# Summing a token's six expert rows: seven terms on TensorE, or three additions on VectorE and four terms on TensorE

### What is the reference?

```python
x = x + _layernorm(attn(_layernorm(x)))                # x2 in the kernel
h = _layernorm(x)
routed_out = sum over the token's 6 experts of weight * expert(h)
shared_out = silu(g) * u @ shared_down.T
x = x + _layernorm(routed_out + shared_out)
```

### What was edited?

VectorE waits for a tile's load, adds the rows 3 to 5 of each token to the rows 0 to 2 in place, and signals `paired`. TensorE waits for `paired` instead of the load and sums four terms: the shared row and the three pair sums. VectorE's order within a group becomes: two pair additions, the statistics of the group before, two pair additions, the result of the group two before.

```diff
         def _(pe):
             for n in range(NT):
                 g, t = n // GT, n % GT
-                pe.wait_ge(loaded[n % WIDE], 16 * (n // WIDE + 1))
+                pe.wait_ge(s["paired"], n + 1)
                 if g >= 4 and t == 0:
                     pe.wait_ge(s["norm"], g - 3)
                 nc.tensor.matmul(total[g % 4][:, t], c["ident"][:], tok["shared"][:, n, :], start=True, stop=False)
-                for k in range(TOPK):
+                for k in range(TOPK // 2):
                     last = nc.tensor.matmul(total[g % 4][:, t], c["ident"][:], yg[:, n % WIDE, k, :], start=False,
-                                            stop=(k == TOPK - 1))
+                                            stop=(k == TOPK // 2 - 1))
                 last.then_inc(s["summed"], 1)
...
-            for g in range(NG):
-                stats(g)
-                if g:
-                    nbias(g - 1)
-                    result(g - 1)
-            nbias(NG - 1)
-            result(NG - 1)
+            def pair(n):
+
+                dve.wait_ge(loaded[n % WIDE], 16 * (n // WIDE + 1))
+                nc.vector.tensor_tensor(yg[:, n % WIDE, 0:TOPK // 2, :], yg[:, n % WIDE, 0:TOPK // 2, :],
+                                        yg[:, n % WIDE, TOPK // 2:TOPK, :], ALU.add).then_inc(s["paired"], 1)
+
+            for g in range(NG + 2):
+                if g < NG:
+                    pair(GT * g)
+                    pair(GT * g + 1)
+                if 1 <= g < NG + 1:
+                    stats(g - 1)
+                if g < NG:
+                    pair(GT * g + 2)
+                    pair(GT * g + 3)
+                if g >= 2:
+                    nbias(g - 2)
+                    result(g - 2)
```

More of the change, by code:

```diff
@@ L1744, in combine @@
     WIDE = 4
-    names = "summed stats mean_var var rstd nbias norm result"
+    names = "paired summed stats mean_var var rstd nbias norm result"
     y_of = y_rows[0:B * T * SLOTS, :].rearrange("(n p k) h -> n p k h", p=128, k=SLOTS)
```

### Where does the old version spend its time?

One profiled execution on the slowest core, in us unless ns is written; L12 is line 12 of the kernel. 1 busy time (PEld: TensorE's weight loads), 2 busy tenths in 40 slices (PEclk: granted clock), 3 DMA queues, 4 the chain that ended last, 5 costly groups with the idle time before them and its releaser, 6 DMA issues. The chain is left out here.

```text
span 1624.7 us, 42612 instructions
## 1 busy us (share of the span) xinstructions
PE 1345.7 (83%) x11434; PEld 1070.9 (66%) x11435; DVE 1063.8 (65%) x4365; ACT 824.3 (51%) x2286; POOL 502.0 (31%) x520
## 2 busy tenths in 40 slices
PE   3767999999999999746776830799999999999797
PEld 3636777777777777624544510688888888888686
DVE  2335888888888888667888742466666666666022
ACT  3537788887888888423242200354555545455011
POOL 6200000000000000016677775344444444444000
PEclk9977999999999999868887865799999999999899
DMA  4212443444434435313232332566566655664685
GB/s 145 83 29 73 137 159 123 160 137 128 166 123 151 147 123 171 111 52 109 86 118 104 108 111 86 169 181 179 180 186 181 181 179 179 183 181 140 240 300 192
DMA packets 141013, 235.39 MB, mean 145 GB/s; under 512 B 38690, under 2 KB 98724, under 8 KB 140836
## 3 DMA queue, kind: packets, MB, share of 16 engines
q1 hardware_dynamic: 84192, 140.00, 27.1%
q0 software_dynamic: 20352, 57.37, 9.7%
q10 hardware_dynamic: 36420, 37.44, 8.5%
HBM read 109.29 MB, written 125.44 MB: 144 GB/s over the span
## 5 line engine op out<-in xcount | busy, mean ns | idle before, releaser
L1572 POOL DMA_INDIRECT y_rows<-p_y,p_to x228 | 218.7, 959 | 263.8 <-ACT p_y L1731 226.0
L1622 PE MATMUL p_y<-p_w,p_hT 88*128 x912 | 235.5, 380 | 0.0
L1366 POOL DMA_INDIRECT x_rows<-row,scatter_to x192 | 189.1, 985 | 99.9 <-issue 56.5
L1705 ACT ACTIVATE p_th<-p_h 128x176 f32<-128x176 f32 x230 | 72.9, 317 | 289.4 <-DVE p_picked L1659 192.8
L766 POOL TENSOR_TENSOR small<-small,c_minus_half 128x1 f32<-128x1 f32 x32 | 30.4, 950 | 595.0 <-DVE small L867 595.0
L1604 PE MATMUL p_h<-p_w,p_xT 128*128 x920 | 191.1, 331 | 11.9 <-issue 5.2
L1675 DVE SCALAR_TENSOR_TENSOR p_h<-p_th,p_h 128x176 f32<-128x176 f32 x230 | 77.7, 338 | 144.7 <-ACT p_th L1705 144.5
L1622 PEld LDWEIGHTS p_y<-p_w,p_hT 88*128 88x128 f32 x912 | 155.5, 191 | 12.4
L1604 PEld LDWEIGHTS p_h<-p_w,p_xT 128*128 128x128 f32 x920 | 138.9, 191 | 37.3 <-issue 30.7
L780 DVE SCALAR_TENSOR_TENSOR acc<-xw,c_conv_w,acc 128x128 f32<-128x128 f32 x480 | 142.8, 347 | 26.1 <-ACT acc L667 21.6
L712 ACT ACTIVATE xbd<-xdt 32x128 f32<-32x128 f32 x512 | 156.5, 306 | 5.8 <-DVE xdt L814 0.2
(11 more groups left out here) (248 smaller groups left out, 2748.7 us busy)
## 6 DMA issues: line engine op xcount, KB each, us to landing
x_rows<-fill SPq DMA_DIRECT2D x64, 959.0 KB, 7.3
p_xe<-x_rows ACTq DMA_DIRECT2D x234, 137.0 KB
p_y<-y_rows SPq DMA_DIRECT2D x32, 768.0 KB, 5.7
p_w<-in_w SPq DMA_DIRECT2D x128, 176.0 KB
p_x<-in_x SPq DMA_DIRECT2D x16, 512.0 KB, 3.7
et<-cum_rows SPq DMA_DIRECT2D x128, 64.0 KB, 3.0
xin<-in_x SPq DMA_DIRECT2D x32, 128.0 KB, 2.1
out<-p_res ACTq DMA_DIRECT2D x8, 512.0 KB, 4.1
```

Source lines behind the costliest of these rows:

```text
L1366: nc.gpsimd.indirect_dma_start(tok["x_rows"], bass.IndirectOffsetOnAxis(ap=tok["scatter_to"][:, r, t, k:k + 1], axis=0), tok["row"][:, r, ...
L1572: pool.indirect_dma_start(y_rows, bass.IndirectOffsetOnAxis(ap=to[:, q], axis=0), ys[:, q], None)\
L1622: last = nc.tensor.matmul(ps_y[q % 2][:, 0:H], hT[:, q % 2, k * TILE:(k + 1) * TILE], w2[:, bass.ds(buffer, 1), k * H:(k + 1) * H].rearran ...
```

### How fast was the old version?

| what | before |
| --- | --- |
| time, median of 3 runs | 1625.85 us |
| time of the profiled execution | 1626.56 us |
| span of the profiled execution | 1624.7 us |
| mean granted TensorE clock over the span | 0.923 |
| first load of the last stage issued | 1508.6 us |
| first sum of the last stage starts | 1513.3 us |
| loads of the last stage, issue to landing, min / median / max | 4.1 / 5.7 / 9.4 us |

### Faster or slower?

Change in run time: -0.81%.

| kernel | time, median (lowest to highest) | ratio to before, 95% interval |
| --- | --- | --- |
| before | 1625.85 us (1625.42 to 1626.06), 3 runs | |
| after | 1614.24 us (1609.13 to 1614.29), 3 runs | 0.9919, 0.9889 to 0.9948 |

The change makes the kernel 11.6 us faster, 0.81%; the interval is 8.5 to 18.0 us. The profiled execution of after took 1614.29 us, with a span of 1612.4 us.

A forecast was written before the change was run, and what follows sets the result against it. TensorE bounds the last stage at 3.02 us per tile, afterwards transfers at 2.7 us: 10 us saved over 31 tiles, 1 us given back by the first addition, 1.3 us saved on the last sum. Forecast 1614 us, range 1604 to 1622 us.

The forecast's parts named there:

- That step of the prediction: Last stage: TensorE, busy 10.00 of 10 us, sets the pace at 3.02 us per tile of seven float32 terms.
- the 1.73 us per tile for four terms: TensorE, last stage: eight instructions of 0.216 us per tile, 6.9 us per group of four against 12.1 us.
- 10 us from the pace: Last stage: 31 tiles after the first, each 2.7 us instead of 3.02 us, save 10 us.
- 1 us lost to the first addition: Start of the last stage: the first pair addition on VectorE gives back 1 us of the saving.
- 1.3 us from the last sum: End of the last stage: TensorE's last sum is 1.3 us shorter.
- The next limit: Last stage's transfers: 3.67 MB per group at 340 GB/s, 10.8 us per group or 2.7 us per tile.
- The step that failed: Last stage's transfers: 305 and 291 GB/s at shares 0.89 and 0.87, so a full share gives about 340 GB/s.
- 0.92 us for an addition: VectorE, last stage: a pair addition over 768 columns, scaled from 1226 ns for 1024 columns; 3.7 us per group.
- 9.3 us for a group: VectorE, last stage: additions, statistics, result and its wait for ScalarE, under 12.1 us; if it ruled, the kernel near 1604 us.
- The tail: Behind the last sum, from 1612.55 us to the end before the change: order and length stay the same.
- The way to a slower kernel: Last stage: gaps drop TensorE's clock for good, 3.46 us per tile, kernel near 1640 us; chance of slower 0.04.

### Why was the prediction right, and where its reasons were off?

**What made the kernel faster.** TensorE was the engine that set the pace of the last stage, busy 10.00 of 10 us, and the change takes three of its seven terms per tile away. With three terms of zeros put back on TensorE and all else left as changed, the kernel took 1626.61 us beside 1624.52 us for the kernel before (ratio 1.0018, interval 1.0002 to 1.0033), and a tile 3.03 us, as before. With them back, the whole gain is gone. That step of the prediction, and the 1.73 us per tile for four terms, stood: in the changed kernel a tile's eight instructions follow each other in 0.43 + 1.29 us where the clock is full.

**The total.** 1614 us was forecast, 1614.24 measured. The terms of the prediction (10 us from the pace, 1 us lost to the first addition, 1.3 us from the last sum) give 10.3 us and so 1615.5 us; nothing in it stands for the other 1.5 us. In the profiled execution the stage itself gained 15.3 us, and the program ahead of the stage, which was not changed, happened to take 3.0 us more. So part of the agreement is luck. The first load of the stage came between 1501.1 and 1511.6 us over six kernels with the same program ahead of it, so a forecast of the whole time could not have been surer than some microseconds.

Two things, worth 6.2 us, stand behind the stage's larger gain, and a longer tail (below) took 1.1 us back. The pace became 2.58 us per tile and not 2.7: 3.7 us. And the first tile of before was no tile of 3.02 us: it took 5.5 us, at a granted clock that was still at its lower level.

```profile
1513.34 1.22 PE p_total L1776 x2
1514.56 4.30 PE p_total L1778 x12
```

So the 31 steps from the first sum to the last took 96.2 us before, and not 31 x 3.02 = 93.6, and 80.0 us after.

**The next limit was misnamed.** The prediction said that transfers at a full rate of 340 GB/s would set 2.7 us per tile; it named the four buffers and VectorE's stops beside them, but put no price on either. The pace was 80.04 us / 31 = 2.58 us, so the number was near; the reason was not. With eight load buffers in place of four the same kernel moved 415 to 421 GB/s for 50 us and took 1595.06 us, 86.3 us for the stage against 100.8. And without the additions on VectorE, still with four buffers and the same loads, the rate was 377 GB/s and the stage 90.8 us.

What limited the changed kernel was the round trip of its four buffers, 10.4 us on average from one load into a buffer to the next: the load 6.5 us, the wait of the landed rows for VectorE 0.4 us (2.25 us at most), and 3.5 us for the addition (0.96 us), TensorE's sum and the wait for it. So 2.4 loads were under way on average between the first landing and the last, 3.0 without the additions and 5.6 with eight buffers, and the rates over the same stretches rise with them: 335, 377 and 408 GB/s. Where the wait for VectorE is long, it is for a result that waits about 2 us for ScalarE while the next addition stands behind it. The chain of waits goes through such a result three times, and loads of about 8 us stand in it at 1545.3, 1567.3 and 1588.0 us, one for every eight tiles. Eight buffers cover this round trip. How much of it another place for the result in VectorE's order would save with four buffers was not tried; the mean wait of 0.4 us suggests that it is little.

**The step that failed** was to divide the rate by the busy share, 305 GB/s / 0.89, about 340, and to take it for the ceiling. The share does not grow in step with the rate: 305 GB/s at 0.89 before, 397 at 0.99 after, 421 at 1.02 with eight buffers, which by the same division would be 343, 401 and 413.

**The size of VectorE's work.** Forecast were 0.92 us for an addition and 9.3 us for a group, though the terms named (3.7 us of additions, 2.1 of statistics, 2.0 of waiting and 1.23 for the result) add up to 9.0. The addition took 955 ns. A group took 8.71 us where VectorE was not kept waiting for loads (eight buffers): instructions that follow each other directly overlap at their ends, 1.74 us for two additions and 1.34 for four statistics that are recorded with 415 ns each. VectorE is therefore not the limit in the changed kernel either, where a group takes 10.3 us.

**The tail was not unchanged.** The prediction kept its order and its length. From the end of the last sum to the end of the span it is 12.15 us before and 1612.4 - 1599.2 = 13.2 us after. The new order puts the result of the group two earlier ahead of the last group's statistics:

```profile
1599.19 1.22 DVE p_res L1813
1600.41 1.34 DVE p_st L1794 x4
```

**The way to a slower kernel,** a TensorE that falls to its lower clock for good, did not come. The mean granted clock between the first addition and the last landing was 0.94. The clock was at the lower of its two levels (1.2 in place of 2.4 GHz) when the stage began, as before the change, and fell to it once more, from about 1559.2 to 1562.5 us. TensorE had been idle for 2.17 us in one piece; its next sum began at the full clock, the clock fell under it, and six instructions took 2.35 instead of 1.29 us.

```profile
1558.40:1559.00 0.60, 0.60 (x3) 0.55 (x4) 0.60 (x1) 0.00 (x0) 0.00 (x0) 1.00 1.01 399
1559.50:1562.50 3.00, 3.00 (x8) 2.36 (x7) 2.46 (x10) 0.00 (x0) 1.25 (x1) 0.50 0.72 264
```

It did not fall after another gap of 2.17 us at 1580 us. What sets the two cases apart stays open. The fall cost about 1.7 us on the chain ((2.35 - 1.29) + (0.85 - 0.43) + (1.51 - 1.29)). The Trainium skill, "TensorE: Matmul & The Clock Gate", section "HAM oscillation", describes matmuls that start cold after each wait for a load. This trace differs: only the stage's first tile, after 11.84 us without work, started at the lower clock.

### What carries over to other kernels?

When work moves from the engine that sets the pace to one with time to spare, add up what the next limit will be, and look at the buffers' round trip (load, wait in the new engine's order, work, release) before the bandwidth: here the number of buffers, sized for the old pace, left 14.5 us of a 100.8 us stage unused. A transfer's ceiling is not the present rate divided by the present busy share; read it from a stretch in which many transfers are under way. Where an in-order engine that now feeds the pace waits for another engine's result, the next feed stands behind it; what moving such a wait is worth was not tried here.

### What did the runs show of the hardware?

GpSimd's power of 128 x 4 numbers takes 1.01 us when VectorE is not in a pair addition and 1.64 us when it is issued during one (median of the changed kernel 1644 ns; 1007 ns without the additions), while the additions keep their 949 to 959 ns. One such pair:

```profile
1540.57 0.95 DVE L1819 TENSOR_TENSOR p_y<-p_y 128x768 f32<-128x768 f32 x1
1540.74 1.64 POOL L1786 TENSOR_TENSOR p_small<-p_small,c_minus_half 128x4 f32<-128x4 f32 x1 [8.66 <-DVE p_small L1801]
```

It ends 0.86 us after the addition does. It costs nothing here, as its result is needed only after the next pair addition. The Trainium skill, "SBUF — State Buffer", section "Who interferes with whom", says that a VectorE instruction with two inputs in SBUF contends with a GpSimd instruction that reads SBUF, and that the order of issue decides which of the two waits. This trace agrees where the addition was issued first. In the one case in which it was issued second, 0.07 us after the power at 1531.03 us, neither was held up: the power took 1.04 us and the addition 0.96 us.
